# Batch boundary: a projection and the mean squares between the last transposes, and GpSimd's indirect transfers spread and in threes

**Trace summary.** How to read it: one execution, slowest core, us unless ns; L and a number is a source line. 1 busy time by engine, 2 the same in 40 slices (tenths; PEclk the granted TensorE clock), 3 DMA queues, 4 the chain that set the end, 5 groups by cost and what they waited for, 6 DMA issues and landing times.

```text
span 1276.0 us, 19287 instructions
## 1 busy us (share of the span) xinstructions
PE 1197.4 (94%) x6137; PEld 764.1 (60%) x6137; DVE 810.2 (63%) x1923; ACT 478.3 (37%) x1124; POOL 390.1 (31%) x462
## 2 busy tenths in 40 slices
PE   6899999999999999999979999999787999999988
PEld 3666666665665566666547777776445455465454
DVE  6476777797768877796533334336686686675431
ACT  2465626553555626552301111111433525426210
POOL 0154013373434513373710000213674461401100
PEclk9799999999999999999989999999878999999989
DMA  9999999999960200011458888973211021000000
GB/s 333 409 420 419 421 421 420 420 419 417 420 247 18 77 7 1 2 50 52 163 147 268 265 267 283 291 262 99 71 45 58 20 63 33 25 18 1 1 17 17
DMA packets 86621, 235.74 MB, mean 185 GB/s; under 512 B 9712, under 2 KB 20624, under 8 KB 86288
## 3 DMA queue, kind: packets, MB, share of 16 engines
q1 hardware_dynamic: 68112, 192.80, 40.5%
q0 software_dynamic: 9216, 25.18, 6.0%
q10 hardware_dynamic: 9216, 16.78, 3.5%
HBM read 66.96 MB, written 167.77 MB: 184 GB/s over the span
## 4 chain that ended last, share of the span: by engine, by line
PE 77%; DVE 13%; issue 3%; ACT 3%; SPq 1%; DMA 1%; POOL 1%; ACTq 0%; POOLq 0%; DVEq 0%
PE bank L637 8%; PE bank L668 5%; PE bank L651 5%; PE bank L1570 4%; PE bank L1548 4%; PE bank L1809 3%; PE bank L1815 3%; PE bank L739 3%; PE bank L1826 3%; PE bank L1579 3%; PE bank L1557 2%; PE bank L1533 2%; PE bank L1860 2%; PE bank L564 2%; PE bank L577 2%
## 5 line engine op out<-in xcount | busy, mean ns | idle before, releaser
L859 ACT ACTIVATE r<-bank,negmax 128x128 f32<-128x128 f32 (+3 forms) x256 | 133.6, 527 | 174.9 <-DVE negmax L1030 173.6
L637 PE MATMUL bank<-r 128*128 128x512 f32 (+3 forms) x512 | 172.9, 446 | 3.1 <-ACT r L837 2.8
L1030 DVE TENSOR_REDUCE negmax<-bank 128x1 f32<-128x384 f32 (+3 forms) x176 | 112.1, 637 | 50.9 <-PE bank L640 49.0
L1168 POOL TENSOR_TENSOR r<-r,tables 128x256 f32<-128x256 f32 x56 | 44.8, 800 | 319.5 <-ACT r L823 313.7
L1418 POOL DMA_INDIRECT sent<-r,slots x96 | 94.9, 988 | 67.5 <-issue 40.4
L1657 DVE COPY r<-bank 128x512 f32<-128x512 f32 x64 | 41.2, 685 | 116.5 <-PE bank L1579 72.1
L651 PE MATMUL bank<-tables,r 128*128 128x128 f32 x640 | 102.5, 279 | 6.6 <-DVE r L1044 5.9
L651 PEld LDWEIGHTS bank<-tables,r 128*128 128x128 f32 x640 | 68.7, 141 | 46.9 <-issue 31.8
L637 PEld LDWEIGHTS bank<-r 128*128 128x128 f32 x512 | 76.6, 191 | 22.2 <-issue 15.2
L1065 DVE COPY late<-bank 128x384 f32<-128x384 f32 (+1 forms) x112 | 67.3, 601 | 26.3 <-PE bank L651 26.1
L1435 POOL DMA_INDIRECT r<-sent,slots x16 | 15.2, 950 | 213.7 <-DMA sent<-r 210.1
(11 more groups left out here) (289 smaller groups left out, 2463.3 us busy)
## 6 DMA issues: line engine op xcount, KB each, us to landing
sent<-gath SPq DMA_DIRECT2D x8, 16384.0 KB, 93.7
r<-waT_dram SPq DMA_DIRECT2D x64, 304.0 KB, 3.2
r<-sent SPq DMA_DIRECT2D x64, 256.0 KB, 3.7
sent<-r ACTq DMA_DIRECT2D x64, 256.0 KB, 3.9
w2buf<-wcT_dram SPq DMA_DIRECT2D x64, 48.0 KB, 3.5
r<-w_o_dram SPq DMA_DIRECT2D x1, 2048.0 KB, 21.7
sent<-gath SPq DMA_DIRECT2D x2, 1024.0 KB, 60.2
out_dram<-x SPq DMA_DIRECT2D x4, 512.0 KB, 3.1
```

The lines of the kernel that those rows point to most:

```text
L637: nc.tensor.matmul(at[:, m * w:(m + 1) * w], QT[g % 2][:, h, i * P:(i + 1) * P], KT[:, 0:w], start=(m == 0), stop=False)
L859: last = nc.scalar.activation(prob_of(g, u)[:, c], score_bank(g, u)[:, c], ACT.Exp, bias=negmax[:, n:n + 1], scale=1.0, accum_out=rowsum[: ...
L1030: nc.vector.tensor_reduce(negmax[:, cols], score_bank(g, u)[:, 0:len(hs) * w] .rearrange("p (h n) -> p h n", h=len(hs)), axis=AX.X, op=ALU ...
L1168: api.tensor_tensor(ta, q, c, ALU.mult).then_inc(parts_done, 1)
```

**Timings so far.**

| | before |
|---|---|
| median of 3 runs | 1278.07 us |
| the profiled execution, its own time | 1277.79 us |
| its span | 1276.0 us |
| TensorE matmul busy | 1197.4 us (94%) |
| VectorE busy | 810.2 us (63%) |
| ScalarE busy | 478.3 us (37%) |
| GpSimd busy | 390.1 us (31%) |
| share of TensorE in the chain that ended last | 77% |
| share of VectorE in that chain | 13% |
| 96 indirect sends, GpSimd busy | 94.9 us, 988 ns each |
| mean granted TensorE clock | 0.974 |

**Task.**

```python
x = L0_attn_x                                        # (4, 512, 256)
# latent attention, 16 heads: 128 plain and 64 rotary features in q and k, 128 in v
q = rmsnorm(layernorm(x) @ w_qa) @ w_qb              # latent 192
kv_c, k_rope = split(layernorm(x) @ w_kva)           # latent 64, and rotary keys
x = x + softmax(mask(q @ k.T * scale)) @ v @ w_o
# mixture of 64 experts, the best 6 of each token, and a shared expert
p = softmax(layernorm(x) @ gate_w.T); w, idx = top_k(p, 6); w = w / sum(w)
x = x + sum_k w[k] * expert[idx[k]](layernorm(x)) + shared(layernorm(x))
# state-space layer in chunks, then a gated feed-forward of ternary weights
x = x + mamba(layernorm(x))
x = x + (silu(x_ @ gate.T * gate_s) * (x_ @ up.T * up_s)) @ down.T * down_s   # x_ = layernorm(x)
```

**Change tried.**

- In the three slots after a batch's last group (slots NU to NU + 2), TensorE now runs the third projection of the next batch ahead of the transposes of slot NU and the first mean squares ahead of those of slot NU + 1. Both ran behind the third slot before. They take the score banks that come free one after another, and the first rotary products take other banks with them. The second values product of a batch's last group goes from slot 10 to slot NU. ScalarE's place for it moves with it, ahead of the third square.
- VectorE: three of the six weighing steps of the routing leave the fourth head group. In the second and third batch boundary they run behind the rotary keys; for the routing done in the last batch they run in slots 1, 3 and 5 of the fourth group. One half of the running ranks moves from slot 7 to slot 6 of the second group.
- GpSimd: the 24 sends of a batch ran from the fourth group's turns on; now seven of them run before the fourth group's scores do, each behind a given exponential, and 17 behind the exponentials of the fourth group. The sends of the last batch and the gathers of the state-space layer go in threes, each behind a step of TensorE.

```diff
@@ values_at
             if g % GROUPS == GROUPS - 1:
-                return {6: 0, 10: 1, NU + LAG: 2}.get(at)
-            return {8: 0, 10: 1, NU + 4: 2}.get(at)
+                return {6: 0, 10 if g == BATCH * GROUPS - 1 else NU: 1, NU + LAG: 2}.get(at)
+            return {9 if g % GROUPS == 1 else 8: 0, 10: 1, NU + 4: 2}.get(at)
@@ banks
+        def free_bank(b, k):
+            return bank[SCORE[(NU * GROUPS * b - k) % len(SCORE)]]
         def proj_bank(b, m):
-            return bank[(QUERY[m] if m < 2 else 2) if b else m]
+            if b == 0:
+                return bank[m]
+            return bank[QUERY[m]] if m < 2 else free_bank(b, 3)
         def square_bank(b):
-            return bank[0 if b else 3]
+            return free_bank(b, 2) if b else bank[3]
+        def first_rope_banks(b):
+            return (bank[6], bank[7], free_bank(b, 1), bank[3]) if b else (bank[6], bank[7], bank[0], bank[1])
@@ project, m == 2
-                    need(pe, A["exp"], NU * GROUPS * b)
+                    need(pe, A["exp"], NU * GROUPS * b - 2)
@@ mean_squares, n == 0
-                    need(pe, A["exp"], NU * GROUPS * b)
+                    need(pe, A["exp"], NU * GROUPS * b - 1)
@@ first_ropes
+                need(pe, A["exp"], NU * GROUPS * b)
@@ att_tensor
                 for at in range(NU, NU + LAG):
+                    if more and at == NU:
+                        project(b + 1, 2)
+                    if more and at == NU + 1:
+                        mean_squares(b + 1, 0)
                     slot(b * GROUPS + GROUPS - 1, at, False)
-                if more:
-                    mean_squares(b + 1, 0)
-                    project(b + 1, 2)
@@ att_scalar
                 if more:
+                    slot(b * GROUPS + GROUPS - 1, NU, False)
                     squares(b + 1, 2)
@@ att_vector, route_slot
                 if hg == 1 and at == 6:
                     route.running(c, 6, (0, 1))
+                    route.running(c, 6, (2, 3))
                 if hg == 1 and at == 7:
-                    route.running(c, 6, (2, 3))
                     route.ranks(c, 6)
-                if hg >= 2 and at in (5, 7, 9):
-                    route.weigh(c, 3 * (hg - 2) + (at - 5) // 2)
+                if hg == 2 and at in (5, 7, 9):
+                    route.weigh(c, (at - 5) // 2)
+                if hg == 3 and c == BATCH - 2 and at in (1, 3, 5):
+                    route.weigh(c, 3 + at // 2)
@@ att_vector, boundary
                     inverse(b + 1, 0)
                     rope_keys(b + 1)
+                    for k in range(3, TOPK if b else 3):
+                        route.weigh(b - 1, k)
                 residual(b, 0)
@@ att_pool
+            def send_behind(b, hg, u, m):
+                pool.wait_ge(A["exp"], NU * (GROUPS * b + hg) + u + 1)
+                send(b - 1, m)
                 for hg in range(1, GROUPS):
+                    if b and hg == GROUPS - 1:
+                        send_ready(pool, b - 1)
+                        send_behind(b, hg - 1, 0, 0)
+                        send_behind(b, hg - 1, 1, 1)
                     for i in range(TB):
                         turn(GROUPS * b + hg, i)
-                        if b and hg == GROUPS - 1 and i % 2:
-                            if i == 1:
-                                send_ready(pool, b - 1)
-                            for m in range(4):
-                                send(b - 1, 2 * (i - 1) + m)
+                        if b and hg == GROUPS - 1 and i < 2:
+                            send(b - 1, 2 + i)
                 if b:
-                    g = GROUPS * b + GROUPS - 1
-                    for n_sent in range(HG * TB):
-                        pool.wait_ge(A["exp"], NU * g + n_sent * NU // (HG * TB) + 1)
-                        send(b - 1, 2 * TB + n_sent)
+                    for m, u in enumerate((8, 9, 10)):
+                        send_behind(b, GROUPS - 2, u, 4 + m)
+                    left = TB * TOPK - 7
+                    for m in range(left):
+                        send_behind(b, GROUPS - 1, m * NU // left, 7 + m)
@@ return_pool and its calls in ssm_pool
-        def return_pool(pool, t):
+        def return_pool(pool, t, halfway=None):
             for k in range(TOPK):
+                if k == TOPK // 2 and halfway:
+                    pool.wait_ge(*halfway)
-            for i in range(RING):
-                return_pool(pool, TB + i)
+            return_pool(pool, TB, (S["br"], 1))
+            pool.wait_ge(S["br"], 3)
+            return_pool(pool, TB + 1, (S["bcd"], 2))
+            pool.wait_ge(S["z"], 2)
+            return_pool(pool, TB + 2, (S["z"], CH))
                 if b + 2 < BATCH:
-                    for i in range(RING):
-                        return_pool(pool, n + 2 * TB + i)
+                    return_pool(pool, n + 2 * TB, (S["out"], n + 1))
+                    pool.wait_ge(S["out"], n + 2)
+                    return_pool(pool, n + 2 * TB + 1, (S["y1"], n + TB))
+                    pool.wait_ge(S["br"], CH * (b + 1) + 2)
+                    return_pool(pool, n + 2 * TB + 2, (S["bcd"], 2 * (b + 1) + 2))
@@ sends of the last batch
                 for n in range(h * TB * TOPK // 2, (h + 1) * TB * TOPK // 2):
+                    if n == 5:
+                        pool.wait_ge(R["lg"], BATCH + 1)
+                    if n == 8:
+                        pool.wait_ge(R["count"], BATCH + 1)
                     send(BATCH - 1, n)
```

More of the change, by code:

```diff
@@ L557, in row_values, with rope_product @@
                 last.then_inc(A["vt"], 1)
-            def rope_product(g, half, at):
+            def rope_product(g, half, to):
                 heads_ = slice(g % GROUPS * HG, (g % GROUPS + 1) * HG)
@@ L563, in rope_product @@
                     i = 2 * half + t
-                    nc.tensor.matmul(bank[at[t]][:, 0:HG * DR], cq1[:, i * P:(i + 1) * P],
+                    nc.tensor.matmul(to[t][:, 0:HG * DR], cq1[:, i * P:(i + 1) * P],
                                      wr1[:, heads_, :].rearrange("p h c -> p (h c)"), start=True, stop=False)
@@ L567, in rope_product @@
                     i, r = 2 * half + t, slice(QL2 * t, QL2 * (t + 1))
-                    nc.tensor.matmul(bank[at[t]][:, 0:HG * DR], cq2[r, i * P:(i + 1) * P],
+                    nc.tensor.matmul(to[t][:, 0:HG * DR], cq2[r, i * P:(i + 1) * P],
                                      wr2[r, heads_, :].rearrange("p h c -> p (h c)"), start=False, stop=True)\
@@ L603, in first_ropes @@
                 pe.wait_ge(A["cq"], 3 * b + 3)
-                rope_product(g, 0, (6, 7))
-                rope_product(g, 1, (1, 3) if b else (0, 1))
+                need(pe, A["exp"], NU * GROUPS * b)
+                rope_product(g, 0, first_rope_banks(b)[0:2])
+                rope_product(g, 1, first_rope_banks(b)[2:4])
             def first_latents(b):
@@ L685, in slot @@
                             pe.wait_ge(A["qs"], QSTEPS * (g + 1) + 2)
-                        rope_product(g + 1, half, QUERY)
+                        rope_product(g + 1, half, [bank[at_] for at_ in QUERY])
                     if at in LATENTS_AT:
@@ L819, in row_values, with q_copy @@
                 nc.scalar.copy(V.rearrange("p i c -> p (i c)"), square_bank(b)[:, 0:TB * KVL]).then_inc(A["v"], 1)
-            def q_copy(g, i, at):
+            def q_copy(g, i, src):
                 act.wait_ge(A["q"], (TB + 1) * g + i + 1)
-                nc.scalar.copy(qs[:, i, :], bank[at][:, 0:HG * DR]).then_inc(A["qs"], 1)
+                nc.scalar.copy(qs[:, i, :], src[:, 0:HG * DR]).then_inc(A["qs"], 1)
             def pairs(t):
@@ L841, in first_ropes @@
             def first_ropes(b):
-                for i, at in enumerate((6, 7, 1, 3) if b else (6, 7, 0, 1)):
-                    q_copy(GROUPS * b, i, at)
+                for i, src in enumerate(first_rope_banks(b)):
+                    q_copy(GROUPS * b, i, src)
             def first_latents(b):
@@ L880, in slot @@
                         for t in range(2):
-                            q_copy(g + 1, 2 * ROPES_AT[at] + t, QUERY[t])
+                            q_copy(g + 1, 2 * ROPES_AT[at] + t, bank[QUERY[t]])
                     if at in LATENTS_OUT:
```

**Estimate beforehand.** The prediction took TensorE to bound the kernel where the change acts. From 1278.1 us it took 2.3 us for the boundaries, 4.5 for the weighing and 1.2 for the gathers, giving 1270.1 us, range 1261 to 1277 us.

**After the run.** Change in run time: +0.47%.

The changed kernel took 1282.3 us (median of 20 runs, 1279.49 to 1288.97), the kernel before in the same series 1276.15 us (20 runs, 1273.01 to 1280.64). The ratio is 1.0047, with a 95% interval of 1.0034 to 1.006: slower by about 6 us, where 1270.1 us had been forecast, 8 us under the 1278.1 us of the kernel before.

A forecast was written before the change was run, and what follows sets the result against it.

The forecast's parts named there:

- VectorE has about that much free time: Second and third batch boundary: three weighing steps, 2.5 us together, fit VectorE's waits for first output product and second mean squares.
- The order of projection and mean squares: Batch boundaries: TensorE work moved ahead of the last transposes gains 1.7 us in the first, 0.3 us in the others, 2.3 in all.
- The weighing out of the fourth group: Fourth group: weighing steps leaving it gain 1.5 us for each of the three routed batches, 4.5 us.
- The gathers in threes: Stretch from 920 to 990 us, where TensorE idles 14 us: they free VectorE and gain 1.2 us.
- The sends: GpSimd's sends of a batch: spreading them alone brings nothing.

**Why the prediction was wrong.**

The forecast was 1270.1 us, 8 us faster than the 1278.1 us of the kernel before; the change made the kernel 6 us slower (1282.3 us beside 1276.15, ratio 1.0047, 1.0034 to 1.006).

**The main cause** is two moves that each give TensorE a longer wait than it had. One is a line of the diff that the prediction never priced: the first values product of each second group went from slot 8 to slot 9, next to the second one in the same bank. TensorE waits there for ScalarE's copy, 0.2 us in the first batch and 1.6 us in each of the other three; the move costs 0.6 us and three times 1.5 us. With that line alone put back the kernel took 1277.15 us in place of 1282.3, and the ratio to the kernel before fell from 1.0047 to 1.0011. The other is the place of the three weighing steps of the routing, work of VectorE: with them back in the fourth group too, the kernel took 1271.86 us, ratio 0.9969. By the starts of VectorE's maximums of the scores, compared between the traces, the two are worth 5.1 us and 7.3 us (3.0 us in each of two batches and 1.4 in the last), more than the whole loss; the other parts were a gain.

**"VectorE has about that much free time" in the boundary: the step that failed in the forecast's own terms.** The prediction let the three weighing steps, 2.5 us, run in VectorE's wait for the first output product, and wrote in the same paragraph that the last evacuation would come later and the first reciprocal start no earlier. That reciprocal came 1.6 us later behind the last maximum, and this used up most of the same free time: between the two reciprocals VectorE idles 1.85 and 0.63 us in the kernel before, and 0.19 and 0.63 us with the new order where no weighing stands there. The three steps take 2.8 us with their gaps. They stood on the chain from 319.64 to 322.45 us and held the second reciprocal back by some 2 us. One stretch of free time was given out twice. With the weighing behind the latents in VectorE's order, in the same boundary, and the values product put back, the kernel took 1270.38 us, and each boundary cost nothing instead of 3.4 us.

**The clock was left out.** The wait at the end of that chain grew from 0.49 to 2.44 us, and behind it the granted clock was about half in the second and third boundary of both kernels that had the weighing in its changed place, and in none of the others. That is 1.6 of the 3.4 us.

**The order of projection and mean squares** was counted with 1.7 us in the first boundary and 0.3 us in the other two. Alone on the kernel before it gave 0.1 us in the first and 1.4 us in each of the others (the kernel took 1271.63 us beside 1274.83). In the first boundary VectorE sets the pace, not TensorE: the work was moved ahead, and the wait moved behind it, to the last two transposes and evacuations, so that the first output product began 9.8 us behind the last maximum as before. The others gain where a weighing step stands in slot 9 just ahead and holds the last maximum back: in all four such boundaries of two kernels the first output product begins 8.35 to 8.43 us behind that maximum, in the others with the new order 9.77 us. Where the weighing has left slot 9, this gain is gone.

**The weighing out of the fourth group** was counted with 1.5 us for each of three batches. By the last maximum it is 1.9 us for two, but 1.4 us of that is what the new order gives anyway where the weighing stays. Both terms together, 0.3 and 1.5 us for a late batch, were about right: with the weighing later in the boundary 1.83 us came. In the last batch the steps don't leave the group but move to slots 1, 3 and 5, which costs 1.36 us; the prediction counted a gain there.

**The gathers in threes** were counted with 1.2 us, from a stretch where TensorE idles 14 us at a clock of 0.83. Alone they gave nothing (1277.26 us beside 1274.83, ratio 1.001, 0.9993 to 1.0027), with the same clock of 0.83. The 3.8 us that the changed kernel seems to win there in its trace go with a clock of 0.92; the kernel with the new order alone, which has the old gathers, wins 1.6 us there.

**The sends** were counted with nothing. The third groups of the three routed batches are 0.45 to 0.66 us faster in every kernel that has the new sends and the new ranking, and not in the one with the new order alone. Which of the two does it is open.

**What stays open.** The changed kernel's trace is 4.5 us late before the first maximum, at a half clock that lasts 20.5 us instead of 13.7; the kernel with the values product back has 17.1 us and 1.2 us, the others are within 0.4 us. The work there is the same, and the profiled execution of the changed kernel was 4.4 us longer than its median, so this looks like chance and not like the change, but one profile of each can't show it. The located steps come to 8.1 us, the medians to 6 us (4.3 to 7.7); what makes the difference is open too.

**What to carry to other kernels.**

Free time of an engine in a chain can be spent once. When a change makes the chain start later and also puts work into its gap, subtract the lateness from the gap first, and ask whether work that nobody waits for can stand behind the step that others wait for: the same 2.8 us cost 3.4 us in one place and nothing in the other. Two moves that fill the same idle time don't add up: the new order alone gave 1.4 us a late batch, the fourth group without the weighing reads 1.9 us faster, and both together gave 1.83 us. Price every line of a diff, the one-number ones too: two products that share a bank need the copy between them, and that copy has a place in another engine's order. To find a loss, take one instruction that comes in the same order in both traces and follow the difference of its starts; the steps of it name the places within a tenth of a microsecond, where medians with a spread of several us can't.

**What the runs showed of the hardware.**

A wait of TensorE of 2.44 us, in a stretch where it was busy for 3.96 of 6.40 us, was followed by about half the clock for 3.4 us, in both late boundaries of both kernels that had such a wait; where the wait was 0.49 us in the same place, the granted clock stayed at 1.00. The length of a wait alone doesn't decide it: a wait of 2.84 us stands at 58 to 62 us in all seven traces, and the clock stood at half behind it in four of them and not in three, which makes 1.7 us between two traces. The Trainium skill says in "TensorE: Matmul & The Clock Gate", Part 1 (The HAM clock gate), that a monitor of the engine's activity passes all clock pulses or half of them, by how busy the engine has been. By that rule the traces agree: two levels, and the low one behind the wait. The low clock's price here was 1.6 us beside the wait's 1.9.

Single additions of VectorE with two operands in on-chip memory took up to 4.05 us where 0.485 us is the rule, and products of GpSimd of 1.9 us each ran beside them (3.75 us for two). The longest addition of the kernel with the gathers in threes and both long ones of the kernel before (2.95 and 2.48 us) ended 0.3 us behind the end of such a product. The weighing in its late place shows the same on a small scale: a step of 0.28 us takes 0.62 us once GpSimd's rotary products begin at 323.02 us. The Trainium skill states in "SBUF — State Buffer", section "SBUF: two separate sides", that VectorE, with two such inputs, and a GpSimd instruction that reads this memory share a pair of ports; the one that starts first holds it for its whole instruction, and the other one waits. By that rule the traces agree: it was the products, not the gathers, that ran beside the long additions, and the gathers in threes leave them there.
